# First loads shared between two engines, and GpSimd's row additions split and put behind a wait, in a two-layer cross-attention kernel

**Profile.** How to read it: one execution, slowest core, us unless ns; L and a number is a source line. 1 busy time by engine, 2 the same in 40 slices (tenths; PEclk the granted TensorE clock), 3 DMA queues, 4 the chain that set the end, 5 groups by cost and what they waited for, 6 DMA issues and landing times.

```text
span 149.9 us, 3384 instructions; the slowest of 8 cores (147.6 to 149.9 us)
## 1 busy us (share of the span) xinstructions
PE 139.6 (93%) x1142; PEld 116.6 (78%) x1142; DVE 118.5 (79%) x354; ACT 95.0 (63%) x245; POOL 39.3 (26%) x57
## 2 busy tenths in 40 slices
PE   6989999996999999979999999999999999899960
PEld 5757898774888888979889999988787986676560
DVE  0338996899999969899886585665839999999873
ACT  4033464665999992497564796694128989999400
POOL 0218706265313161400000000000002660764411
PEclk9999999999999999999999999999999999999996
DMA  4899899777000002956999978500000000000012
GB/s 130 233 295 337 250 154 222 305 265 250 23 2 4 0 4 92 264 204 212 242 304 280 327 268 235 195 15 0 0 4 0 0 4 4 0 0 4 2 70 70
DMA packets 7632, 19.75 MB, mean 132 GB/s; under 512 B 832, under 2 KB 2112, under 8 KB 7616
## 3 DMA queue, kind: packets, MB, share of 16 engines
q1 hardware_dynamic: 7616, 19.55, 44.0%
HBM read 19.02 MB, written 0.52 MB: 130 GB/s over the span
## 4 chain that ended last, share of the span: by engine, by line
PE 73%; DVE 8%; ACT 7%; DMA 5%; issue 2%; SPq 1%; POOL 1%; DVEq 1%; POOLq 0%; ACTq 0%
PE bank L425 35%; PE bank L1396 7%; PE bank L1452 6%; DMA raw<-pieces 5%; PE bank L1325 5%; PE bank L1342 4%; PE bank L1386 4%; DVE ring1lo L411 3%; PE bank L1424 3%; PE bank L1493 2%; ACT pr L694 2%; PE bank L1316 2%; DVE pr L955 2%; ACT pT L706 2%; PE bank L1431 1%
## 5 line engine op out<-in xcount | busy, mean ns | idle before, releaser
L694 ACT ACTIVATE pr<-pr,nmax 128x256 f32<-128x256 f32 (+1 forms) x64 | 28.2, 447 | 4.0 <-DVE nmax L955 4.0
L955 DVE CUSTOM_DVE_ANT_0 pr<-bank,madd 128x128 f32<-128x128 f32 (+1 forms) x96 | 25.7, 329 | 1.9 <-PE bank L1386 1.8
L593 POOL TENSOR_TENSOR pr<-pr,nmax 128x512 f32<-128x512 f32 x8 | 8.3, 1040 | 55.5 <-DVE nmax L955 55.5
L1396 PE MATMUL bank<-columns_sb,pr 128*128 128x128 f32 x128 | 17.1, 276 | 1.5 <-DVE V L936 1.4
L1396 PEld LDWEIGHTS bank<-columns_sb,pr 128*128 128x128 f32 x128 | 14.1, 140 | 4.4 <-issue 2.8
L694 ACT ACTIVATION_READ_ACCUMULATOR pr<-pr,nmax 128x1 f32 x64 | 12.2, 191 | 0.0
L729 ACT ACTIVATE pr<-bank,columns_sb 128x256 f32<-128x256 f32 x16 | 7.5, 471 | 6.5 <-PE bank L425 6.4
L706 ACT ACTIVATE pT<-bank 128x512 f32<-128x512 f32 x17 | 9.7, 589 | 2.1 <-PE bank L1396 2.1
L974 DVE COPY pT<-bank 128x512 f32<-128x512 f32 x15 | 10.0, 687 | 0.5 <-PE bank L1396 0.2
L425 PE MATMUL bank<-QThi,shared 128*128 128x256 f32 x48 | 9.1, 282 | 0.0
L1094 DVE TENSOR_TENSOR KTlo<-pr,KThi 128x256 fp32r<-128x256 f32 x16 | 6.5, 421 | 3.1 <-ACT KThi L678 3.0
(11 more groups left out here) (293 smaller groups left out, 432.0 us busy)
## 6 DMA issues: line engine op xcount, KB each, us to landing
raw<-units SPq DMA_DIRECT2D x22, 512.0 KB, 6.3
raw<-pieces SPq DMA_DIRECT2D x3, 512.0 KB, 8.0
pT<-queries SPq DMA_DIRECT2D x4, 256.0 KB, 9.2
pT<-units SPq DMA_DIRECT2D x2, 512.0 KB, 9.5
x_rows_sb<-x_rows SPq DMA_DIRECT2D x1, 512.0 KB, 15.8
bo_all<-rows SPq DMA_DIRECT2D x2, 256.0 KB, 12.5
raw<-units SPq DMA_DIRECT2D x2, 256.0 KB, 16.6
raw<-pieces SPq DMA_DIRECT2D x1, 256.0 KB, 2.6
```

What stands on the lines that cost most here:

```text
L593: pool.tensor_tensor(scores_in, scores_in, least, ALU.subtract).then_inc(shifted, 1)
L694: last = nc.scalar.activation(part, part, ACT.Exp, bias=nmax[t][:, j * blocks + i:j * blocks + i + 1], scale=-1.0, accum_out=den[t][:, at: ...
L955: last = nc.vector.tensor_tensor_reduce(pr[t][:, j, cols], bank(("S", n, j))[:, cols], madd[:, e, :], -scale, FAR, ALU.add, ALU.min, nmax[ ...
L1396: mm = nc.tensor.transpose(bank(("P", n, j))[:, i * P:(i + 1) * P], pr[n % 2][:, j, i * P:(i + 1) * P], ident)
```

**Timings so far.**

- three timed runs: 151.37, 166.38 and 167.09 us (median 166.38)
- profiled execution, own time: 151.72 us
- its span on the slowest core (cores: 147.6 to 149.9): 149.9 us
- busy: TensorE, weight load: 139.6 us (93%), 116.6 us (78%)
- busy: VectorE, ScalarE, GpSimd: 118.5 us (79%), 95.0 us (63%), 39.3 us (26%)
- chain that ended last: PE 73%, DVE 8%, ACT 7%, DMA 5%
- HBM traffic over the span: 130 GB/s, 19.02 MB read

**Computes.**

```python
# layer 0: h = concat(ctx, x); 16 heads of 32
q  = x @ q_w + q_b
kv = h @ kv_w + kv_b                      # keys and values of 256 rows
attn = softmax(mask(q k^T / 32))
attn_out = attn @ v @ out_w + out_b + x   # out_b + x: the first addition of rows and bias
out = rmsnorm(attn_out) * postnorm_w
y = gelu(out @ mlp_w1 + mlp_b1) @ mlp_w2 + mlp_b2 + x   # mlp_b2 + x: the second
# layer 1: queries from y, keys and values from ctx; 32 query heads, 8 key heads of 16
z = gqa(y, ctx) @ Wo + bo + y
return layernorm(z) * gamma + beta
```

**Modification.** The two halves of the first chunk's key weights are issued by ScalarE, as its first instructions, and SyncE issues only the inputs of that chunk. GpSimd's two additions of rows and bias are each done one entry at a time (128x512 twice, not 128x1024 once), and the first of them waits until the output weights' second low part is there. The consumers count accordingly. In the projections of chunks the pass with the inputs' low part waits for that part alone, and the pass with the weights' low part for that one alone; before, both waited for both.

```diff
--- before.py
+++ after.py
@@ -454,8 +454,7 @@
             @block.sync
             def _(sp):
                 def load_first():
-                    for loaded, cols in zip(first_loaded, (slice(0, 2 * N), slice(2 * N, 2 * N + H // 2), slice(2 * N + H // 2, UNIT))):
-                        sp.dma_start(raw[0][:, cols], pieces_in[0, :, cols]).then_inc(loaded, 16)
+                    sp.dma_start(raw[0][:, 0:2 * N], pieces_in[0, :, 0:2 * N]).then_inc(first_loaded[0], 16)
 
                 def load(u):
                     before = [v for v in in_its_home(u) if v < u]
@@ -569,16 +568,16 @@
                     pool.memset(madd0[:, :, R:2 * R], 0.0).then_inc(zeroed, 1)
                     pool.memset(V1[:, :, :, :, :], 0.0).then_inc(zeroed, 1)
 
-                def residual0():
+                def residual0(e):
+
                     pool.wait_ge(resid_loaded, 32)
-                    pool.tensor_tensor(resid0[:, :, :], x_rows[:, :, :], rows["bo0"][:, :].unsqueeze(1).broadcast_to([P, E, H]),
-                                       ALU.add).then_inc(resid0_ready, 1)
-
-                def residual_mlp():
+                    pool.tensor_tensor(resid0[:, e, :], x_rows[:, e, :], rows["bo0"][:, :], ALU.add).then_inc(resid0_ready, 1)
+
+                def residual_mlp(e):
+
                     pool.wait_ge(mlp_bias_loaded, 16)
-                    pool.wait_ge(resid0_ready, 1)
-                    pool.tensor_tensor(resid_mlp[:, :, :], x_rows[:, :, :], rows["b2"][:, :].unsqueeze(1).broadcast_to([P, E, H]),
-                                       ALU.add).then_inc(resid_mlp_ready, 1)
+                    pool.wait_ge(resid0_ready, e + 1)
+                    pool.tensor_tensor(resid_mlp[:, e, :], x_rows[:, e, :], rows["b2"][:, :], ALU.add).then_inc(resid_mlp_ready, 1)
 
                 def residual1(e):
                     pool.wait_ge(late_loaded, 64)
@@ -604,10 +603,13 @@
                 wait_split(pool, V_UNIT)
                 rest_by_pool(V_UNIT + 1)
                 rounded_by_pool(O_UNIT)
-                residual0()
+                wait_split(pool, O_UNIT + 1)
+                residual0(0)
+                residual0(1)
                 widen(0)
                 rounded_by_pool(K1_UNIT)
-                residual_mlp()
+                residual_mlp(0)
+                residual_mlp(1)
                 widen(1)
                 attended_hi(0)
                 attended_lo(0)
@@ -651,6 +653,11 @@
 
                 evacuated = [0]
 
+                def load_first_weights():
+                    for loaded, cols in zip(first_loaded[1:], (slice(2 * N, 2 * N + H // 2), slice(2 * N + H // 2, UNIT))):
+                        act.dma_start(raw[0][:, cols], pieces_in[0, :, cols]).then_inc(loaded, 16)
+
+                load_first_weights()
                 def query(c):
                     wait_full(act, ("Q0", c))
                     hi_of(("Q0", c), QT[0][:, c, :], bank(("Q0", c))[:, 0:N], ACT.Identity, bias=column(BQ0 + c))
@@ -915,7 +922,7 @@
                     nc.vector.tensor_copy(inv[n % 2][:, :], bank(("I", n))[:, 0:RC * R]).then_inc(emptied(("I", n)), 1)
 
                 def residual0_added(e):
-                    dve.wait_ge(resid0_ready, 1)
+                    dve.wait_ge(resid0_ready, e + 1)
                     wait_full(dve, ("OP", e))
                     nc.vector.tensor_tensor(res[:, e, :], bank(("OP", e))[:, :], resid0[:, e, :], ALU.add)\
                         .then_inc(emptied(("OP", e)), 1)
@@ -1245,7 +1252,7 @@
                 query1(3, 0)
                 mask(4, 2)
                 mask(4, 3)
-                residual("A", 1, resid_mlp, y, (resid_mlp_ready, 1))
+                residual("A", 1, resid_mlp, y, (resid_mlp_ready, 2))
                 total(4, 1)
                 mask(5, 0)
                 turned_rest("yT", 1, hT, N)
@@ -1316,11 +1323,14 @@
                         nc.tensor.matmul(bank((name, c))[:, 0:n], weights_of(unit + k)[0][:, c * P:(c + 1) * P],
                                          hT[0][:, k, 2 * N - n:2 * N], start=k == 0, stop=False)
 
-                def project_rest(name, unit, k, n, cs=range(KC)):
-                    pe.wait_ge(input_rest, k + 1)
-                    wait_split(pe, unit + k if cs[-1] == KC - 1 else (0, "a"))
+                def project_rest(name, unit, k, n, cs=range(KC), passes=PASSES[1:]):
+
                     w = weights_of(unit + k)
-                    for a, b in PASSES[1:]:
+                    for a, b in passes:
+                        if b:
+                            pe.wait_ge(input_rest, k + 1)
+                        else:
+                            wait_split(pe, unit + k if cs[-1] == KC - 1 else (0, "a"))
                         for c in cs:
                             mm = nc.tensor.matmul(bank((name, c))[:, 0:n], w[a][:, c * P:(c + 1) * P], hT[b][:, k, 2 * N - n:2 * N],
                                                   start=False, stop=k == KC - 1 and (a, b) == PASSES[-1])
```

**Predicted.** It took input arrival to bound the first microseconds and, at 31 us, GpSimd's addition slowing VectorE's subtraction, with TensorE otherwise full. Gains of 0.7 + 0.2 + 1.35 = 2.25 us off 151.4 us gave 149.2 us, between 148.0 and 150.9.

**Outcome.** The kernel now needs 9.8% more time.

| | kernel before | changed kernel |
|---|---|---|
| first set of runs, median | 166.38 us (151.37 to 167.09, 5 runs) | 167.16 us (166.49 to 167.60, 5 runs) |
| ratio in that set | | 1.098, 95% interval 1.090 to 1.106 |
| repeat in a later set, side by side | 153.03 us median (18 runs) | 152.97 us median (152.56 to 153.95, 12 runs) |
| ratio of the repeat | | 1.0005, 95% interval 0.9983 to 1.0027 |

In each of the five executions of the changed kernel in the first set two or four cores were granted only 0.82 to 0.83 of TensorE's clock, and the ratio of 1.098 sets two of them beside executions of the kernel before at 151.4 and 151.8 us.

The account below looks back on a forecast made before the run.

Parts of the forecast that it names:

- the forecast gain of 2.25 us: Whole kernel: 0.7 us from earlier loads, 0.2 us from separate pass waits, 1.35 us from the moved additions, off 151.4 us.
- the one on the loads: First microseconds: SyncE sends the second chunk after one issue, not three, 0.88 us earlier; 0.7 us of that counted.
- The strongest way to slower: Start: weights in their own queue land near 8.4 us, first projections some 4 us late, 154 us; slower by over 2%: 0.04.
- The step on the additions: At 31 us: GpSimd's addition costs VectorE's output-weight subtraction 2.2 us; moved behind it, TensorE's 1.35 us of standing returns.
- The 0.2 us for the separate waits of the passes: Second and third chunk: a low-part pass waiting for the inputs alone closes small holes, counted as 0.2 us.

**Why the prediction was wrong.**

**The measured 167 us is the clock of held-back cores, not work that the change adds.** The prediction argued from executions near 151.4 us, in which no core is held back, and gave 149.2 us, with 148.0 to 150.9 us as its range. In the five first runs of the changed kernel two or four cores were granted 0.82 to 0.83 of the clock and spanned 163 to 166 us, while their neighbours at 0.98 to 1.00 spanned 147 to 151 us. Run again later beside the kernel before, the changed kernel took 152.97 us and the kernel before 153.03 us, a ratio of 1.0005 (0.9983 to 1.0027). The kernel before took as long in three of its five first runs (166.4 to 167.1 us), and in the one run of 18 that took 168.42 us cores 2 and 3 were granted 0.81 and 0.82. What sets off the lower grant in one execution and not in the next stays open. So does whether the change makes it more frequent: it came in 5 of 5 runs with the change in the first set and in 0 of 12 in the repeat. The Trainium skill, "TensorE: Matmul & The Clock Gate", section "Seeing it yourself", tells of a peak-current limiter that takes a whole die to 13/16 of the clock once three of its cores run dense matmuls. The level agrees with the 0.81 of these traces; the group does not, since in two runs cores 0 and 1 alone were held back (0.817 and 0.830 in one of them) beside cores 2 and 3 at 0.999 and 0.985.

**On equal clocks the forecast gain of 2.25 us was missed too, and the step that failed is the one on the loads.** It said that SyncE, rid of two issues, sends the second chunk 0.88 us earlier and that 0.7 us of it are kept. The issue did move, from 2.08 to 1.15 us, but the 0.7 us had been read from the wrong wait: ScalarE had waited 4.36 us for the second chunk, TensorE on the same core only 0.35 us, so no more than that could come back there. And the loads that should have gained time lost it. On one core of each pair the first inputs and the first half of the weights came some 2 us later; on core 1 they were used at 5.53 and 6.54 us where they had been used at 3.39 and 3.80 us, TensorE stood 2.35 us, and the second chunk came no earlier (8.40 against 8.37 us). On the other core of each pair the second chunk came about 1 us earlier (on core 0 at 7.16 against 8.30 us), but the second half of the first weights came later (on core 0 at 7.41 against 5.92 us), and TensorE reached the second chunk there at 9.43 us, not 9.11 us. With the loads alone the kernel took 0.4% longer (0.13 to 0.66%). With the loads taken out of the change it took 0.984 of the time before, in the two runs in which no core was held back, against 1.0005 with them. So the loads cost about 1.6%, some 2.5 us, in the company of the other parts, where 0.7 us had been forecast as gain; this size rests on two runs, on another chip than those it is set against.

**A late start cost more than the wait itself, because TensorE then ran at the lower of its two clock levels.** On the longest core of the repeat's profiled execution (151.9 us of 153.94 us) it stood 1.8 us for the inputs and 1.0 us for the second half of the weights, and from 8 to 14 us its granted clock was 0.50, with 1.05 us for two matmuls that take 0.62 us at the upper level. In that execution the four cores with such a fall in the first 16 us spanned 149.4 to 151.9 us, the other four 147.1 to 148.7 us. One of the four had its inputs early (3.68 us) and stood 2.2 us for the second half of the weights; one core with late inputs kept its clock and spanned 148.7 us. The kernel before, and the change without its loads, show no such fall in that time in their traces. The prediction had no term for this.

**What makes the inputs late is what SyncE now sends right behind them.** With the weights held back until the inputs were there, the inputs still landed at 3.5 to 3.8 us on one core of each pair and at 6.0 to 6.7 us on the other. With the second chunk held back instead, and the weights issued at once, the inputs were used at 3.7 to 4.5 us on all eight cores. The first inputs and weights are what everything waits for, and the change put 512 KB directly behind the inputs in SyncE's order, with two more chunks of 512 KB behind that, where two transfers of 128 KB had stood; which of the three chunks does it was not separated. Holding them back did not restore the time, though (0.9964 of the kernel before, 0.9935 to 0.9993): the second chunk was then used at 9.5 to 10.3 us on one core of each pair, and TensorE stood 1.7 to 2.5 us for it. The Trainium skill, "DMA: Bandwidth & Descriptors", section "Issuing engines are not separate DMA queues", says that transfers issued by several engines interleave on the same DMA engines and that only issue time is saved; the trace of core 1 agrees, with 0.9 us of issue saved and nothing landed earlier. Why it is one core of each pair, and which shared part holds it back, was not settled.

**The strongest way to slower was named, came true in part, and was mispriced.** It had the weights in their own queue land only near 8.4 us and TensorE begin 4 us late, for 154 us. On core 1 the two halves of the weights were used at 6.54 and 8.64 us, and the first projection began 2.9 us late, waiting last for the first half. But the inputs were late with it, and a queue of their own did not by itself make the weights late: with the second chunk held back the weights in that queue were first used at 4.0 to 4.7 us. And the gain at the additions covered the loss.

**The step on the additions was right and a little too small.** GpSimd's addition beside VectorE's subtraction stretched the latter to 3.41 us; behind it, the subtraction takes 1.2 us and TensorE's 1.35 us of standing is gone. Alone this part took the time to 0.9883 (0.987 to 0.9897), 1.7 us of 153.0 us, against the forecast 1.35 us. What the prediction did not see is that in the profiled run only cores 1 and 4 met this collision in full (core 2 lost 0.7 us in the subtraction just before); they were the longest at 149.9 and 149.5 us, and so it paid in full. The Trainium skill, "SBUF — State Buffer", section "SBUF: two separate sides", says that a GpSimd operation and a VectorE operation with two SBUF inputs take a shared pair of ports in turn, whoever starts first holding it throughout. The trace agrees: GpSimd began at 31.13 us for 2.51 us, VectorE at 31.31 us, and it lost 2.2 us. Beside VectorE's addition from PSUM no stretching is seen: in the changed kernel that one took 0.69 us at 35.34 us and GpSimd's two additions, begun at 35.51 us, 2.52 us.

**The 0.2 us for the separate waits of the passes holds in the traces.** In the kernel before, the second pass of the second chunk started 1.28 to 1.29 us after the first on all eight cores; with the loads taken out of the change it started after 0.99 to 1.01 us. What these 0.3 us are worth in the end was not separated.

**What to carry to other kernels.**

Price an earlier transfer by the wait of the engine that sets the time (0.35 us here), not by that of the engine that takes the transfer in (4.36 us). Ask of a transfer issued earlier what it now runs beside: the first bytes that all engines wait for should not have a long transfer pressed in right behind them, and the slowest core shows it, not the mean. Look at the clock behind every pause of TensorE in the first microseconds, as the pause can cost more than its length. Keep a GpSimd operation on SBUF away from a VectorE operation with two SBUF operands when the latter lies on the path; one wait gained 1.2% here. And read the granted clock of every core before a ratio: a 10% difference here was no work of the kernel.

**What the runs showed of the hardware that had not been expected.**

The grant of 0.81 to 0.83 came by pairs of cores (0 and 1, 2 and 3, 4 and 5, 6 and 7), any of them. It came in executions of the changed kernel, of the kernel before and of most variants (1 of 5 with the additions alone, 1 of 7 with the loads alone, 2 of 10 with the second chunk held back, 2 of 4 with the loads undone). The one trace that has it shows it from about 14 to 16 us to the end.

The late arrival came by the same pairs. In all four traces in which the second chunk followed the inputs at once, exactly one core of each pair got its inputs some 2 to 3 us late, and not always the same one: cores 1, 2, 4 and 6 in one run, 1, 2, 5 and 7 in another of the same kernel.

The fall of TensorE's clock to 0.50 behind a pause came to some cores and not to others with pauses as long: in the repeat core 7 stood 2.9 us and core 1 2.1 us before the first projection, and only core 7's clock fell.
